# Attention phase: splitting the maxima on GpSimd, copying the output on ScalarE, dealing out the token scatter

## The chip, the cores and the metric

One core of one Trainium2 chip runs one program. The metric is the device time of the whole program in microseconds (us); lower is better. In what follows PE is TensorE, DVE is VectorE, ACT is ScalarE, POOL is GpSimd, and SP is SyncE.

## What is computed

Two transformer layers on x of 8 batches x 512 tokens x 128 features, float32. The change lies in the first layer only:

```
x  = x + attention(layernorm(x)) + experts(layernorm(x))       # layer 1
x  = x + flow_attention(layernorm(x)) + fp4_ffn(layernorm(x))  # layer 2

attention:  16 heads of 8 features, Q, K, V with low-rank additions
            energy = Q K^T / sqrt(8)              per head, 512 x 512
            attn   = softmax(energy), out = attn V, then W_o and bias
experts:    each token goes to 1 of 8 experts (argmax of a router product),
            silu(gate) * up, then down
```

The kernel computes the softmax with true row maxima: first a pass that takes the maximum of every row of energy, then the scores again, transposed, with the negated maximum added by the product itself.

## The kernel before, in words

The program has four blocks one after another, each ended by all engines: a token phase (`token_phase`), the attention (`attention_phase`), the experts (`expert_phase`), and the second layer. The change touches `attention_phase` (L737) alone.

**Tiling.** A batch (n = 0..7) has 4 groups of 4 heads (r = 0..3) and 4 tiles of 128 tokens (t = 0..3): 16 *units*, u = 4r + t. In each unit PE makes four *pairs* (i = 0..3), one for each head of the group: a product for maxima, L823, of the unit that lies 8 units ahead (`AHEAD`), and a product of scores, L841, of this unit. They are 512 columns each, go to banks of PSUM in turns of three (`TURNS`), and use different rows of the array, so the two of a pair run beside each other. DVE reduces each product for maxima to one column of MX (L995); ACT takes exp of each product of scores (L968). A pair can only be issued once the reduction and the exponential of three pairs before are done. After the third and after the fourth pair PE issues half of the products of the exponentials with V of the unit before (`results`, L854, 8 instructions for a half).

**From maxima to scores.** When the four units of a group are reduced, the 128x16 maxima are split into a bfloat16 high part and a rest (`split_maxima`, L1002 and L1004, on DVE, the second waiting for the first). PE turns both parts around (L833, into bank MB), DVE copies them out (L1011, c_MT), and two DMAs of the SP queue (`place_maxima`, L795) put them into rows of the operand Q2. PE waits for these DMAs at the first unit of the group. The split ends units 3, 7, 11 and 15. PE turns in units 6, 8, 12 and 0, after the third pair and ahead of the first half of `results` (`MAXIMA_TURNED`). So the split of unit 3 is wanted three units later, the other three in the very next unit.

**From results to output.** ACT copies the results of a group out of their single bank (L958) once the group is done; the next group's first `results` waits for that copy. PE turns the group (L874) in units 2, 7, 10 and 14 (`GROUP_TURNED`), after each pair one tile; DVE divides by the sums (L1016, L1018). For a whole batch, PE turns the scaled output in unit 3 of the next batch (L882), ACT copies it (L954), PE multiplies by W_o in unit 4 (L890), and DVE adds the product to X in unit 5, after its first reduction (`add_output`, L1025). All these share the bank MB, so they follow each other by semaphores: the turn of unit 6 waits until `add_output` has read it, the turn of unit 7 (L874) until the maxima have been copied out (L1011).

**POOL** computes the tokens' places in a 16-step chain in the first microseconds of the attention (`place_tokens`, L471), then issues 32 indirect DMAs (L783) that scatter the normalised tokens into DRAM, sorted by expert. The expert phase reads them. After that POOL has nothing to do in the attention.

**Start and end.** Ahead of batch 0, PE and DVE go through the maxima of 8 units alone. The splits of groups 0 and 1 fall into this stretch. After batch 7, the last group and the last batch go one step after another through PE, ACT and DVE, and `add_output(7)` is the last instruction of the phase.

Of the kernel before, what the change touches and what calls it, by code (L numbers as in the profile page):

```python
# [10 lines left out]
ALU = mybir.AluOpType  # L11
ACT = mybir.ActivationFunctionType
AX = mybir.AxisListType
ds = bass.ds

P = 128
NB, S, D = 8, 512, 128
TOK = NB * S
TPB = S // P
NT = NB * TPB  # L20
H, HD = 16, 8
QUAD, GRP = 4, 4
# [81 lines left out]
def wait(eng, s, count):  # L104

    if not (isinstance(count, int) and count <= 0):
        eng.wait_ge(s, count)
# [629 lines left out]
def attention_phase(nc, ctx, A, g):  # L737
# [12 lines left out]
    OF = sb("c_OF", [P, S])  # L750
    UNITS = GRP * TPB
# [14 lines left out]
    f_turned, f_copied, y_made, y_added = (sem("c_" + n) for n in ('f_turned', 'f_copied', 'y_made', 'y_added'))  # L766
# [10 lines left out]
    with nc.Block() as block:  # L777
        @block.gpsimd
        def _(pool):
            place_tokens(nc, pool, g)  # L780
            pool.wait_ge(g['cleared'], 16)
            for t in range(NT):
                pool.indirect_dma_start(out=XS[:, :], out_offset=bass.IndirectOffsetOnAxis(ap=SLOT[:, t:t + 1], axis=0),  # L783
                                        in_=XNORM[:, t, :], in_offset=None,
                                        bounds_check=SLOTS - 1, oob_is_err=True).then_inc(scattered, 16)
            pool.wait_ge(scattered, 16 * NT)
# [29 lines left out]
        def _(pe):  # L816
# [9 lines left out]
            def turn_maxima(n, r):  # L826

                pe.wait_ge(mx_split, GRP * n + r + 1)

                wait(pe, o_scaled, GRP * n + r - 2)  # L830
                if r == 2:
                    wait(pe, y_added, n)
                nc.tensor.transpose(PS[0:2 * QUAD * TPB, MB, 0:P // 2].bitcast(BF16), MHL[:, r % 2, :, :, :].rearrange(  # L833
                    "p c j t -> p (c j t)"), identb[:, :]).then_inc(m_turned, 1)
# [116 lines left out]
        def _(act):  # L951
# [3 lines left out]

            def copy_group(n, r):
                act.wait_ge(pv_done, UNITS * n + TPB * (r + 1))
                nc.scalar.copy(OS[:, :], PS[:, OB, :]).then_inc(o_copied, 1)  # L958

            def body(n, par, q, first, last):  # L960
                for u in range(UNITS):
                    r, t = u // TPB, u % TPB
                    for j in range(QUAD):
                        k = QUAD * (UNITS * n + u) + j
                        act.wait_ge(s_made, k + 1)
                        if j == 0:
                            wait(act, pv_done, UNITS * n + u - 1)
                        nc.scalar.activation(PR[:, u % 2, HEAD[j], :], PS[:, SCB + k % TURNS, :], ACT.Exp,  # L968
# [18 lines left out]
            copy_batch(NB - 1)  # L987

        @block.vector
        def _(dve):  # L990
# [6 lines left out]

            def split_maxima(n, r):

                dve.wait_ge(mx_read, QUAD * (UNITS * n + TPB * (r + 1)))  # L1000
                wait(dve, m_turned, GRP * n + r - 1)
                nc.vector.tensor_copy(MHL[:, r % 2, 0, :, :], MX[:, r % 2, :, :]).then_inc(mx_high, 1)  # L1002
                dve.wait_ge(mx_high, GRP * n + r + 1)
                nc.vector.tensor_tensor(MHL[:, r % 2, 1, :, :], MX[:, r % 2, :, :], MHL[:, r % 2, 0, :, :],  # L1004
                                        ALU.subtract).then_inc(mx_split, 1)
# [16 lines left out]
            def add_output(n):  # L1022
                dve.wait_ge(y_made, n + 1)
                x = X[:, ds(n * TPB, TPB), :]
                nc.vector.tensor_tensor(x, PS[:, MB, :].rearrange("p (t d) -> p t d", d=D), x, ALU.add).then_inc(y_added, 1)  # L1025

            def body(n, par, q, first, last):
                for u in range(UNITS):
# [5 lines left out]
                    if u == 5 and not first:  # L1034
                        add_output(n - 1)
# [12 lines left out]
                    if more:  # L1048
                        if t == TPB - 1:
                            split_maxima(mx[0], mx[2] // TPB)  # L1050

            choose_experts(nc, dve, g)
            for u in range(AHEAD):
# [5 lines left out]
                if u % TPB == TPB - 1:  # L1059
                    split_maxima(0, u // TPB)  # L1060
            batches(dve, body)
            scale_group(NB - 1, GRP - 1)
            add_output(NB - 1)
# [616 lines left out]
```

## Time and profile before

| | |
|---|---|
| median of 3 runs | 855.01 us (854.72 to 856.49) |
| profiled execution, its own time | 854.51 us |
| its span on the core | 852.8 us |
| token phase | from 0 to about 69 us |
| attention | about 69 to 475 us |
| experts | about 475 to 585 us |
| second layer | about 585 us to the end |
| busy over the span | PE 85%, DVE 75%, ACT 57%, POOL 19% |

The span and every time of a row below are those of the one profiled execution; 1.7 us of its own time lie around the span. Start times in rows count from the start of the span. A row of the timeline merges neighbouring instructions of one kind: start, length of the whole, engine, line, operation, output <- input with their shapes, their number, and in brackets how long the engine had been idle and on whom it had waited. Bracketed waits of PE are modelled, since matmuls overlap.

### The profile page before, as it was taken

The page shows a single profiled execution, that of the slowest core. Times are in us where ns is not written, and L with a number is a line of the kernel's source. Part 1 is how long each engine was busy: PE and PEld are TensorE (multiplying, and loading weights), DVE is VectorE, ACT ScalarE, POOL GpSimd, SP SyncE. Part 2 cuts the span into 40 slices and gives each one's busy share as a digit, 9 for nine tenths or more (in the row PEclk, how much of TensorE's full clock was granted, in tenths as well). Part 3 has the DMA queues.
Part 4 walks back from the last instruction along what each step waited for, and adds up shares of the span by engine and source line. Part 5 has one row for each costly group of instructions (what it writes and reads, how often), then busy time and mean ns, then how long its engine had stood idle before and what let it go on. Part 6 is the DMA issues. An engine that isn't in the chain of part 4 may idle for free. (4 is left out here: it accounts for less than half of the span.)

```text
span 852.8 us, 14821 instructions
## 1 busy us (share of the span) xinstructions
PE 720.7 (85%) x5292; PEld 388.8 (46%) x5292; DVE 640.1 (75%) x1375; ACT 484.4 (57%) x967; POOL 166.1 (19%) x198
## 2 busy tenths in 40 slices
PE   4566989999999999999999799993678977987895
PEld 2343122333232323323232477772467755865784
DVE  6337999898999899998981256543588888789875
ACT  1331478787888788787878333331345544544561
POOL 4560672000000000000000000003554235334100
PEclk9777699999999999999999999996689988989996
DMA  4226131101110111101000111110000000000000
GB/s 134 80 90 202 56 104 60 47 26 53 30 53 30 52 31 35 48 12 46 26 3 29 35 50 54 54 45 28 13 13 13 13 25 13 20 19 26 2 13 25
DMA packets 39959, 36.37 MB, mean 43 GB/s; under 512 B 5704, under 2 KB 35528, under 8 KB 39888
## 3 DMA queue, kind: packets, MB, share of 16 engines
q1 hardware_dynamic: 31104, 22.56, 8.8%
q10 hardware_dynamic: 6736, 8.67, 3.5%
q0 software_dynamic: 2048, 4.20, 1.6%
q8 instruction: 43, 0.70, 0.3%
q14 instruction: 28, 0.23, 0.1%
HBM read 19.16 MB, written 13.63 MB: 38 GB/s over the span
## 5 line engine op out<-in xcount | busy, mean ns | idle before, releaser
L995 DVE TENSOR_REDUCE c_MX<-PS 128x1 f32<-128x512 f32 x512 | 320.1, 680 | 25.7 <-PE PS L823 24.3
L968 ACT ACTIVATE PR<-PS 128x512 f32<-128x512 f32 x512 | 283.8, 601 | 81.6 <-PE PS L841 78.5
L823 PE MATMUL PS<-K,ARENA 48*128 48x512 bf16 x512 | 186.7, 399 | 18.9 <-DVE c_MX L995 13.4
L841 PE MATMUL PS<-ARENA,K 64*128 64x512 bf16 x512 | 179.9, 389 | 0.0
L854 PE MATMUL PS<-PR,VB 128*32 128x256 f32 x2048 | 164.7, 393 | 1.2 <-ACT PR L968 0.5
L1169 POOL DMA_INDIRECT WALL<-results_sorted,d_slots x32 | 37.1, 1160 | 458.2 <-DVE d_slots L1469 449.7
L823 PEld LDWEIGHTS PS<-K,ARENA 48*128 48x128 bf16 x512 | 44.6, 93 | 164.1 <-DVE c_MX L995 129.2
L854 PEld LDWEIGHTS PS<-PR,VB 128*32 128x32 f32 x2048 | 41.2, 108 | 48.7 <-issue 31.3
L678 DVE TENSOR_TENSOR b_HX<-PS,b_SG 128x352 f32<-128x352 f32 x40 | 21.0, 525 | 54.4 <-ACT b_SG L648 40.5
L600 PE MATMUL PS<-WALL,b_XBT 128*128 x160 | 56.3, 475 | 0.0
L841 PEld LDWEIGHTS PS<-ARENA,K 64*128 64x128 bf16 x512 | 44.1, 93 | 12.1 <-ACT PR L968 6.2
L874 PE MATMUL PS<-ident,c_OS 128*128 128x128 f32 x128 | 41.1, 325 | 3.9 <-DVE c_MT L1011 3.2
L648 ACT ACTIVATE b_SG<-PS 128x352 f32<-128x352 f32 x40 | 18.6, 464 | 36.9 <-PE PS L600 36.9
L1388 ACT COPY WALL<-PS 128x256 f32<-128x256 f32 x32 | 11.9, 372 | 44.8 <-PE PS L1271 44.8
L1271 PE MATMUL PS<-ident,ARENA 128*128 128x128 f32 (+1 forms) x96 | 18.7, 310 | 19.6 <-DVE ARENA L175 19.6
L618 PE MATMUL PS<-WALL,b_HT 128*128 (+1 forms) x240 | 33.4, 275 | 0.5 <-ACT b_YB L653 0.5
L783 POOL DMA_INDIRECT tokens_sorted<-XNORM,SLOT x32 | 31.7, 991 | 10.4 <-issue 9.4
L600 PEld LDWEIGHTS PS<-WALL,b_XBT 128*128 128x128 f32 x160 | 28.0, 195 | 10.2 <-issue 1.0
L874 PEld LDWEIGHTS PS<-ident,c_OS 128*128 128x128 f32 x128 | 17.5, 138 | 32.8 <-issue 31.6
L1286 PE MATMUL PS<-WF,WALL 128*128 128x128 f32 (+1 forms) x192 | 30.7, 302 | 0.6 <-ACT WALL L1389 0.6
L618 PEld LDWEIGHTS PS<-WALL,b_HT 128*128 128x128 f32 (+1 forms) x240 | 29.9, 191 | 0.7 <-issue 0.7
L243 PE MATMUL PS<-ident,XNORM 128*128 128x128 f32 x32 | 7.1, 363 | 26.1 <-POOL XNORM L321 17.5
(225 smaller groups left out, 1158.5 us busy)
## 6 DMA issues: line engine op xcount, KB each, us to landing
WALL<-in_experts ACTq DMA_DIRECT2D x8, 576.0 KB, 3.7
qk_parts<-TURNS SPq DMA_DIRECT2D x8, 512.0 KB, 3.2
ARENA<-qk_parts SPq DMA_DIRECT2D x96, 32.0 KB
K<-qk_parts SPq DMA_DIRECT2D x48, 64.0 KB
tokens_sorted<-zeros ACTq DMA_DIRECT2D x1, 2560.0 KB, 11.4
b_XB<-tokens_sorted SPq DMA_DIRECT2D x40, 64.0 KB, 1.8
results_sorted<-b_YB SPq DMA_DIRECT2D x40, 64.0 KB, 1.5
VB<-V SPq DMA_DIRECT2D x8, 288.0 KB
```

The lines of the kernel that those rows point to most:

```text
L600: mm = nc.tensor.matmul(PS[:, bank + par, 0:I], XBT[:, par, :], WALL[:, ds(e, 1), k:k + I].rearrange("p a i -> p (a i)"), start=True, stop ...
L618: mm = nc.tensor.matmul(PS[:, YBK, 0:D], HT[0:w, lane % 2, c * P:(c + 1) * P], WALL[0:w, ds(e, 1), k:k + P].rearrange("p a h -> p (a h)"), ...
L678: nc.vector.tensor_tensor(HX[:, lane % 2, :], PS[:, UB + lane % 2, 0:I], SG[:, lane % 2, :], ALU.mult).then_inc(h_made, 1)
L783: pool.indirect_dma_start(out=XS[:, :], out_offset=bass.IndirectOffsetOnAxis(ap=SLOT[:, t:t + 1], axis=0), in_=XNORM[:, t, :], in_offset=None,
L823: nc.tensor.matmul(PS[:, k % TURNS, :], Q2[strip, par, r, j % PAIR, t * P:(t + 1) * P], K2[strip, par, r, :], start=True, stop=True).then_ ...
L841: nc.tensor.matmul(PS[:, SCB + k % TURNS, :], K2[strip, par, r, t * P:(t + 1) * P], Q2[strip, par, r, HEAD[i] % PAIR, :], start=True, stop ...
L854: mm = nc.tensor.matmul(PS[32 * j:32 * j + 32, OB, q], VB[:, par, k:k + 32], PR[:, u % 2, j, q], start=(t == 0 and half == 0), stop=(t == ...
L874: tr = nc.tensor.transpose(PS[:, MB, t * P:(t + 1) * P], OS[:, t * P:(t + 1) * P], ident[:, :])
L968: nc.scalar.activation(PR[:, u % 2, HEAD[j], :], PS[:, SCB + k % TURNS, :], ACT.Exp, scale=float(HD) ** -0.5).then_inc(exp_done, 1)
L995: nc.vector.tensor_reduce(MX[:, r % 2, j, t:t + 1], PS[:, k % TURNS, :], AX.X, ALU.max, negate=True).then_inc(mx_read, 1)
L1169: pool.indirect_dma_start(out=YG[:, t, :], out_offset=None, in_=YS[:, :], in_offset=bass.IndirectOffsetOnAxis(ap=slots[:, t:t + 1], axis=0 ...
L1286: mm = nc.tensor.matmul(y, HT[0:w, t % 2, c * P:(c + 1) * P], WF[0:w, (2 * IC + c) * P:(2 * IC + c + 1) * P], start=False, stop=(c == IC - 1))
```

## The change

`split_maxima` leaves DVE and is issued by POOL, for all 32 groups in order (k = 4n + r), with the same two instructions and the same waits. `add_output` is parted: ACT copies the product of W_o from PSUM into a new tile OY in unit 5, ahead of its second exponential (`copy_output`); POOL adds OY to X. The turn of unit 6 waits for ACT's copy now (y_copied), not for the sum; ACT's next copy waits for POOL's sum before. The 32 scatters are issued six at a time, between the splits 1 and 2, 2 and 3, and so on. POOL does the splits 0 and 1 first and `place_tokens` after them. After batch 7, PE's last product is followed by ACT's copy and POOL's sum, for which POOL waits before the phase ends.

```diff
--- before.py
+++ after.py
@@ -748,6 +748,7 @@
     RL = sb("c_RL", [P, TPB, QUAD])
     OT = sb("c_OT", [P, TPB, GRP, QUAD, HD])
     OF = sb("c_OF", [P, S])
+    OY = sb("c_OY", [P, S])
     UNITS = GRP * TPB
     AHEAD = 2 * TPB
     SCB, OB, MB = 3, 6, 7
@@ -763,7 +764,7 @@
     scattered = sem("c_scattered")
     s_made, exp_done, pv_done, o_copied, o_turned, inverted, o_scaled = (sem("c_" + n) for n in (
         's_made', 'exp_done', 'pv_done', 'o_copied', 'o_turned', 'inverted', 'o_scaled'))
-    f_turned, f_copied, y_made, y_added = (sem("c_" + n) for n in ('f_turned', 'f_copied', 'y_made', 'y_added'))
+    f_turned, f_copied, y_made, y_copied, y_added = (sem("c_" + n) for n in ('f_turned', 'f_copied', 'y_made', 'y_copied', 'y_added'))
 
     def batches(eng, body):
 
@@ -777,12 +778,38 @@
     with nc.Block() as block:
         @block.gpsimd
         def _(pool):
-            place_tokens(nc, pool, g)
-            pool.wait_ge(g['cleared'], 16)
-            for t in range(NT):
+            def split_maxima(k):
+                n, r = k // GRP, k % GRP
+                pool.wait_ge(mx_read, QUAD * (UNITS * n + TPB * (r + 1)))
+                wait(pool, m_turned, k - 1)
+                nc.gpsimd.tensor_copy(MHL[:, r % 2, 0, :, :], MX[:, r % 2, :, :]).then_inc(mx_high, 1)
+                pool.wait_ge(mx_high, k + 1)
+                nc.gpsimd.tensor_tensor(MHL[:, r % 2, 1, :, :], MX[:, r % 2, :, :], MHL[:, r % 2, 0, :, :],
+                                        ALU.subtract).then_inc(mx_split, 1)
+
+            def scatter(t):
                 pool.indirect_dma_start(out=XS[:, :], out_offset=bass.IndirectOffsetOnAxis(ap=SLOT[:, t:t + 1], axis=0),
                                         in_=XNORM[:, t, :], in_offset=None,
                                         bounds_check=SLOTS - 1, oob_is_err=True).then_inc(scattered, 16)
+
+            def add_output(n):
+                pool.wait_ge(y_copied, n + 1)
+                x = X[:, n * TPB:(n + 1) * TPB, :]
+                nc.gpsimd.tensor_tensor(x, OY[:, :].rearrange("p (t d) -> p t d", d=D), x, ALU.add).then_inc(y_added, 1)
+
+            AT_ONCE = 6
+            split_maxima(0)
+            split_maxima(1)
+            place_tokens(nc, pool, g)
+            pool.wait_ge(g['cleared'], 16)
+            for k in range(2, GRP * NB):
+                for t in range(min(NT, AT_ONCE * (k - 2)), min(NT, AT_ONCE * (k - 1))):
+                    scatter(t)
+                split_maxima(k)
+                if k % GRP == 2 and k > GRP:
+                    add_output(k // GRP - 1)
+            add_output(NB - 1)
+            pool.wait_ge(y_added, NB)
             pool.wait_ge(scattered, 16 * NT)
 
         @block.sync
@@ -829,7 +856,7 @@
 
                 wait(pe, o_scaled, GRP * n + r - 2)
                 if r == 2:
-                    wait(pe, y_added, n)
+                    wait(pe, y_copied, n)
                 nc.tensor.transpose(PS[0:2 * QUAD * TPB, MB, 0:P // 2].bitcast(BF16), MHL[:, r % 2, :, :, :].rearrange(
                     "p c j t -> p (c j t)"), identb[:, :]).then_inc(m_turned, 1)
 
@@ -953,6 +980,11 @@
                 act.wait_ge(f_turned, n + 1)
                 nc.scalar.copy(OF[:, :], PS[:, MB, :]).then_inc(f_copied, 1)
 
+            def copy_output(n):
+                act.wait_ge(y_made, n + 1)
+                wait(act, y_added, n)
+                nc.scalar.copy(OY[:, :], PS[:, MB, :]).then_inc(y_copied, 1)
+
             def copy_group(n, r):
                 act.wait_ge(pv_done, UNITS * n + TPB * (r + 1))
                 nc.scalar.copy(OS[:, :], PS[:, OB, :]).then_inc(o_copied, 1)
@@ -965,6 +997,8 @@
                         act.wait_ge(s_made, k + 1)
                         if j == 0:
                             wait(act, pv_done, UNITS * n + u - 1)
+                        if u == 5 and j == 1 and not first:
+                            copy_output(n - 1)
                         nc.scalar.activation(PR[:, u % 2, HEAD[j], :], PS[:, SCB + k % TURNS, :], ACT.Exp,
                                              scale=float(HD) ** -0.5).then_inc(exp_done, 1)
                     if t == 0 and r > 0:
@@ -985,6 +1019,7 @@
             batches(act, body)
             copy_group(NB - 1, GRP - 1)
             copy_batch(NB - 1)
+            copy_output(NB - 1)
 
         @block.vector
         def _(dve):
@@ -995,15 +1030,6 @@
                 nc.vector.tensor_reduce(MX[:, r % 2, j, t:t + 1], PS[:, k % TURNS, :], AX.X, ALU.max,
                                         negate=True).then_inc(mx_read, 1)
 
-            def split_maxima(n, r):
-
-                dve.wait_ge(mx_read, QUAD * (UNITS * n + TPB * (r + 1)))
-                wait(dve, m_turned, GRP * n + r - 1)
-                nc.vector.tensor_copy(MHL[:, r % 2, 0, :, :], MX[:, r % 2, :, :]).then_inc(mx_high, 1)
-                dve.wait_ge(mx_high, GRP * n + r + 1)
-                nc.vector.tensor_tensor(MHL[:, r % 2, 1, :, :], MX[:, r % 2, :, :], MHL[:, r % 2, 0, :, :],
-                                        ALU.subtract).then_inc(mx_split, 1)
-
             def copy_maxima(n, r):
                 dve.wait_ge(m_turned, GRP * n + r + 1)
                 wait(dve, m_placed, 16 * M_DMAS * (GRP * n + r))
@@ -1019,11 +1045,6 @@
                                         RL[:, :, :].unsqueeze(3).to_broadcast([P, TPB, QUAD, HD]),
                                         ALU.mult).then_inc(o_scaled, 1)
 
-            def add_output(n):
-                dve.wait_ge(y_made, n + 1)
-                x = X[:, ds(n * TPB, TPB), :]
-                nc.vector.tensor_tensor(x, PS[:, MB, :].rearrange("p (t d) -> p t d", d=D), x, ALU.add).then_inc(y_added, 1)
-
             def body(n, par, q, first, last):
                 for u in range(UNITS):
                     r, t = u // TPB, u % TPB
@@ -1031,8 +1052,6 @@
                     mx = ahead(n, par, u)
                     if more:
                         maximum(*mx, 0)
-                    if u == 5 and not first:
-                        add_output(n - 1)
                     if u == 5 and first:
                         name_blocks(nc, dve, g)
                     if more:
@@ -1045,10 +1064,6 @@
                         scale_group(n, r - 1)
                     if u == GROUP_TURNED[0] and not first:
                         scale_group(n - 1, GRP - 1)
-                    if more:
-                        if t == TPB - 1:
-                            split_maxima(mx[0], mx[2] // TPB)
-
             choose_experts(nc, dve, g)
             for u in range(AHEAD):
                 for j in range(QUAD):
@@ -1056,11 +1071,8 @@
                 if u == TPB:
                     copy_maxima(0, 0)
                     count_blocks(nc, dve, g)
-                if u % TPB == TPB - 1:
-                    split_maxima(0, u // TPB)
             batches(dve, body)
             scale_group(NB - 1, GRP - 1)
-            add_output(NB - 1)
 def second_layer_phase(nc, ctx, A, g, out):
```

## Rows read from the trace of the kernel before

**Rows 1.** Busy us by stretch: length, PE, PEld, DVE, ACT, POOL, PEclk, DMA share, GB/s.

```profile
188.30:235.20 46.90, 44.96 (x418) 14.72 (x416) 43.59 (x86) 37.76 (x70) 0.00 (x0) 1.00 0.13 38
```

**Rows 2.** Timeline of batch 2, units 5 to 7.

```profile
204.74 4.00 ACT L968 ACTIVATE PR<-PS 128x512 f32<-128x512 f32 x7
...
205.16 0.68 DVE L1025 TENSOR_TENSOR X<-PS,X 128x512 f32<-128x512 f32 x1
...
205.75 4.27 DVE L995 TENSOR_REDUCE c_MX<-PS 128x1 f32<-128x512 f32 x7
...
207.09 0.39 PE L823 MATMUL PS<-K,ARENA 48*128 48x512 bf16 x1 [0.21 <-DVE c_MX L995]
...
208.60 0.39 PE L823 MATMUL PS<-K,ARENA 48*128 48x512 bf16 x1
...
209.94 0.20 DVE L1011 COPY c_MT<-PS 32x128 bf16<-32x128 bf16 x1
...
210.29 0.30 PE L874 MATMUL PS<-ident,c_OS 128*128 128x128 f32 x1 [0.40 <-DVE c_MT L1011]
```

**Rows 3.** Timeline of batch 2, units 12 and 13.

```profile
224.78 0.17 DVE L1002 CAST c_MHL<-c_MX 128x16 bf16<-128x16 f32 x1
...
224.81 0.39 PE L823 MATMUL PS<-K,ARENA 48*128 48x512 bf16 x1
...
225.09 2.48 DVE L995 TENSOR_REDUCE c_MX<-PS 128x1 f32<-128x512 f32 x4
...
225.22 0.23 PE L833 MATMUL PS<-identb,c_MHL 128*32 128x128 bf16 x1
...
226.85 0.59 ACT L958 COPY c_OS<-PS 128x512 f32<-128x512 f32 x1
...
227.02 0.39 PE L823 MATMUL PS<-K,ARENA 48*128 48x512 bf16 x1
...
227.62 0.39 PE L823 MATMUL PS<-K,ARENA 48*128 48x512 bf16 x1 [0.21 <-DVE c_MX L995]
```

**Rows 4.** Timeline of batch 2, units 7 to 9.

```profile
212.67 0.69 DVE L995 TENSOR_REDUCE c_MX<-PS 128x1 f32<-128x512 f32 x1 [0.44 <-PE PS L823]
...
213.77 0.17 DVE L1002 CAST c_MHL<-c_MX 128x16 bf16<-128x16 f32 x1
...
214.06 2.48 DVE L995 TENSOR_REDUCE c_MX<-PS 128x1 f32<-128x512 f32 x4
...
216.60 0.39 PE L823 MATMUL PS<-K,ARENA 48*128 48x512 bf16 x1 [0.21 <-DVE c_MX L995]
...
216.91 0.42 PE L854 MATMUL PS<-PR,VB 128*32 128x256 f32 x4
```

**Rows 5.** Timeline, places and scatter: DVE's last step, then POOL's.

```profile
87.97 0.42 DVE L468 TENSOR_REDUCE r_nblk<-r_over 128x8 f32<-128x256 f32 x1
...
88.46 0.19 POOL L483 COPY r_ends<-r_nblk 128x8 f32<-128x8 f32 x1 [25.33 <-DVE r_nblk L468]
88.71 0.19 POOL L486 COPY r_ends<-r_ends 128x1 f32<-128x1 f32 x1
88.98 0.21 POOL L487 TENSOR_TENSOR r_ends<-r_ends 128x7 f32<-128x7 f32 x1
...
96.44 0.98 POOL L783 DMA_INDIRECT tokens_sorted<-XNORM,SLOT  x1 [0.31 <-issue]
```

**Rows 6.** Groups of instructions of POOL over the span: a sum of 128x512.

```profile
L1190 POOL TENSOR_TENSOR X<-X,brow 128x512 f32<-128x512 f32 x8 | 10.1, 1267 | 25.5 <-DVE TURNS L1517 25.5
```

**Rows 7.** Timeline ahead of batch 0.

```profile
88.31 7.26 DVE L995 TENSOR_REDUCE c_MX<-PS 128x1 f32<-128x512 f32 x12
...
95.90 2.48 DVE L995 TENSOR_REDUCE c_MX<-PS 128x1 f32<-128x512 f32 x4
```

**Rows 8.** Busy time, columns as in the first group, around the start of batch 0.

```profile
95.00:102.00 7.00, 6.80 (x37) 1.42 (x37) 5.91 (x12) 4.71 (x8) 5.48 (x6) 0.50 0.21 66
```

**Rows 9.** Timeline of the end of the phase.

```profile
474.35 0.69 DVE L1025 TENSOR_TENSOR X<-PS,X 128x512 f32<-128x512 f32 x1 [2.58 <-PE PS L890]
```

## The prediction

> **What bounds the kernel now.** First the busy time by stretch. From batch 1 on, a batch takes 46.9 us: PE is busy 44.96, DVE 43.59, ACT 37.76 and POOL nothing [rows 1] (batches 1 to 6 read alike, batch 7 is a little shorter). The clock is at its upper level, 2.4 GHz, throughout. No engine is free enough for "the bound" to be one engine; PE and DVE share it by turns. Then the timeline of one batch, for the places where PE waits for DVE; the amounts that it brackets are modelled, since matmuls overlap, so I reckon with starts. In units with transposes (2, 3, 4, 7, 10, 14) PE has extra work, DVE stands idle between reductions, and nothing taken from DVE counts. In the others DVE reduces without a gap, at (4.27 - 0.69) / 6 = 0.597 us each, and a pair of PE starts only when the reduction three before is over [rows 2 to 4]. What is taken from DVE counts there, until PE, or ACT, is the next to be late.
>
> **Units 5 to 7, the sum leaves DVE.** Now L1025 starts at 205.16, the next reduction at 205.75, then seven reductions without a gap, the copy of the maxima at 209.94, and PE, idle for it 0.40, turns the group at 210.29 [rows 2]. Without the sum DVE is 0.59 earlier. ACT gets a copy at the same place. ACT also runs seven exponentials without a gap from 204.74, (4.00 - 0.60) / 6 = 0.57 each [rows 2]. A copy takes 0.59 by itself, like L958 [rows 3], and some 0.5 of pitch, so the third exponential of unit 5 goes from 204.74 + 2 x 0.57 = 205.88 to about 206.37, is done at 206.97, and lets the pair start that DVE lets start at 207.09 now. So most of DVE's gain in unit 6 is taken by ACT; PE gains 0.1 and issues the pair of 208.60 at 208.50. Its product reaches DVE some 0.43 later, at 208.93, where the reduction now begins at 209.33 (0.61 ahead of the copy at 209.94, DVE being behind). So the copy of the maxima, and with it L874, comes 0.40 earlier. Unit 7 is PE's own, so it keeps that. Batches 1 to 7: 7 x 0.40 = 2.8 us. Bounds: 0 if ACT takes all, 0.50 if nothing (0.40 idle and 0.1). In batch 0 other work of DVE (`name_blocks`) stands at this place, and nothing is gained.
>
> **The splits of units 11 and 15.** In unit 12, where the split of unit 11 falls, the last reduction ends at 224.74 (the cast that waits for it starts at 224.78), the next starts at 225.09; without the split it would start at 224.65, 0.09 ahead of that end, as reductions overlap. So DVE gains 0.44. PE issued its third pair at 224.81 and turns the maxima at 225.22, right after the split; it could not turn before 225.12, since what follows a pair starts 0.31 behind it, as at 216.60 to 216.91 [rows 3, 4]. POOL must answer: a hop DVE to POOL (88.39 to 88.46, 0.07), a copy and a gap (88.71 to 88.98, 0.27), a sum of two 128x16 operands (0.21 for 7 columns, so 0.22), and a hop to PE, taken as the same 0.07 [rows 5]. That makes 0.63, with a second wait ahead 0.65: the turn comes at 224.74 + 0.65 = 225.39, **0.17 later than now**. PE sits idle and everything behind it in its queue is 0.17 later: both halves of `results`, the pairs, ACT's exponentials. Three products wait for DVE, so DVE does not run dry. The next place where DVE holds PE is the third pair of unit 13, at 227.62; DVE would allow it 0.44 earlier, at 227.18, PE at 227.02 + 0.22 + 0.17 = 227.41, and the `results` behind it wait for ACT's copy L958 of the bank, now 226.85 to 227.44, then 227.61, so they can start at 227.41 + 0.31 = 227.72 instead of 227.62 + 0.31 = 227.93. Gain, rounded, 0.22. The split of unit 15 has the same pattern; both exist in batches 0 to 6 (batch 7 takes no new maxima in its second half): 14 x 0.22 = 3.1 us. Bounds: 0.44 if POOL answers as fast as DVE, and nothing if its chain takes 0.87 instead of 0.65. For that its sum would have to take 0.44; the nearest row above is 1.27, for 512 columns [rows 6], and between the two 16 columns are (1.27 - 0.21) x 9 / 505 = 0.02 above the one for 7, so I stay at 0.22 to 0.23, near the row that it is nearest to.
>
> **The split of unit 7.** Here DVE scales a group between the last reduction (212.67 to 213.36) and the split (213.77), so POOL starts earlier than DVE does now and answers at 214.01, ahead of DVE's 214.15. Only the split's place on DVE goes, at most 213.77 to 214.06, 0.29, and the pair at 216.60 waits for DVE [rows 4]. I take 0.25, in 8 batches: 2.0 us; bounds 0 and 0.29. The split of unit 3 is followed by PE's heavy units and wanted three units later: nothing.
>
> **Ahead of batch 0.** Here DVE alone sets the pace, and twice a split stands between reductions (the second from 95.57 to 95.90, where the pitch would give 95.48) [rows 7]: 0.9 us for the two. But until about 102 us PE runs at 0.50 of its clock, 1.2 GHz, after long waits for DVE, and is busy 6.80 of 7.00 us [rows 8]. If the clock comes up at the same moment, part of the 0.9 is spent on slow work. I take 0.6; bounds 0.1 and 0.9.
>
> **The end.** Now DVE's sum runs 474.35 to 475.04 and ends the phase for all engines [rows 9]. Afterwards ACT's copy (0.59), a hop of 0.07 and POOL's sum (1.27, the mean of L1190) [rows 6] stand there: 1.93 instead of 0.69, **+1.2 us**; bounds +0.9 and +1.6. In the other batches POOL's sum has units 5 and 6 before it, and is hidden: the next split is at the end of unit 7. The copy's own wait for that sum is 46 us old.
>
> **The scatter.** A scatter keeps POOL 1.28 us (0.98 and 0.30 of issue), six 7.7, while splits are 46.9 / 4 = 11.7 apart. The first six start late, since `place_tokens` now follows split 1: placing to the second scatter takes 88.46 to 96.44, 8.0 us [rows 5], so from about 95.4 to 103.4, and the sixth is over near 109.5. Split 2 waits for it, but is wanted only in unit 6, three units after its maxima. The next six are over near 117.3; split 3 is due near 118.6. So POOL is free each time, and the last scatter, near 165 us instead of 135, is long before the experts at 475. Cost nothing; with that cover gone, the delay of one split, once, under 2 us. SP's queue gets the maxima as early as now relative to the unit that needs them, as both ends of unit 6 move together.
>
> **Sum.** 2.8 + 3.1 + 2.0 + 0.6 - 1.2 = 7.3 us less than this execution's own 854.5 (852.8 of span and 1.7 around it): 847.2. The median of the runs shown is 0.5 above that execution, so the forecast is **847.7 us**.
>
> **Rivals.** (a) *POOL answers late, slower than before.* At the 14 turns each 0.1 us of POOL's chain beyond 0.65 costs 1.4 us, and beyond about 0.95 the 8 others pay too. From a chain of 1.1 us the change loses; at 1.35 (two operations of 0.55 instead of 0.2) it is 14 x (0.87 - 1.35) + 8 x (0.25 - 0.40) + 2.2 = 5.7 us slower, 860.7. For it: POOL's durations are rough, and no row shows POOL between DVE and PE within a batch. Against it: its chained small operations run at 0.27 each [rows 5]. The Trainium skill (GPSIMD Engine Reference, Engine selection) says to keep elementwise work on VectorE, since GpSimd takes about twice as long with two inputs. The trace agrees for the large sum, 1.27 against 0.68 [rows 2, 6]. 0.07.
> (b) *The turns swallow the splits*, a chain near 0.87: the 3.1 goes, 850.8. 0.13.
> (c) *ACT becomes the bound of units 5 to 7*: its copy holds the pairs as long as DVE's sum did, the 2.8 goes, 850.5. For it: ACT is without a gap there [rows 2]. 0.14.
> (d) *The change does not do what it says*: PE's 44.96 of 46.9 is the real bound and DVE's relief turns into DVE's idle time. Then only the start and the end move: +0.6, 855.6. 0.07.
> (e) *More*: the chain answers within DVE's time and ACT's copy costs nothing: 14 x 0.44 + 8 x 0.29 + 7 x 0.50 + 0.9 - 0.9 = 12.0, 843.0. 0.08.
> The forecast has 0.51.
>
> **Numbers.** A measurement of this kernel tells 0.2% (1.7 us) from no change. Faster: the forecast, (b), (c) and (e), 0.86. Same: (d), 0.07. Slower: (a), 0.07. The range leaves out (a), (d) and half of (e), 0.18, and takes in (b) and (c) together with a longer end: 844.5 to 852.5.
>
> **What would show it.** DVE's reductions of unit 12 follow those of unit 11 without a gap. The wait of L833 for POOL's MHL appears at about 0.2 to 0.3 us, 14 times or somewhat more. A batch takes 46.9 - 0.40 - 0.44 - 0.25 = 45.8 us. The end of PE's last product is 1.9 us ahead of the phase's end. L874 of unit 7 still waits for L1011, but by less. The forecast is wrong if L833 waits 0.6 us or more, or if the batch stays above 46.5.

## The result and the profile after

The changed kernel takes 851.74 us (median of 20 runs, 848.5 to 858.3) against 855.24 of the kernel before (20 runs, 852.0 to 857.6): a ratio of 0.9964 [0.9948 to 0.9979], 3.1 us. That is inside the range, but the forecast of 847.7 promised more than twice as much. The profiled execution has a span of 849.9 us, 2.9 less than that of before. So the question is where the rest went.

**Within a batch.** The busy time of batch 2 stands first (columns as in [rows 1]).

```profile
184.03:229.67 45.64, 44.52 (x418) 14.76 (x416) 42.03 (x77) 37.56 (x71) 2.92 (x9) 1.00 0.13 39
```

It takes 45.64 where [rows 1] has 46.90 (46.92 from first exponential to first exponential). DVE is busy 1.56 less, POOL 2.92 more, and the batch is shorter than the 45.8 forecast. By units: units 5 to 7 fall from 9.12 to 8.52 us (0.59 less; forecast 0.40), units 8 and 9 from 4.98 to 4.75 (0.23; forecast 0.25), units 12 and 13 and units 0 and 1 by 0.23 each (forecast 0.22 each).

Timeline of units 5 and 6 of batch 2, after, in answer to [rows 2] (reductions are now L1030, exponentials L1002, the copy of the maxima L1037):

```profile
199.73 4.87 DVE L1030 TENSOR_REDUCE c_MX<-PS 128x1 f32<-128x512 f32 x8 [0.84 <-PE PS L850]
...
200.41 0.59 ACT L986 COPY c_OY<-PS 128x512 f32<-128x512 f32 x1
...
200.87 3.63 ACT L1002 ACTIVATE PR<-PS 128x512 f32<-128x512 f32 x7
...
201.08 1.27 POOL L798 TENSOR_TENSOR X<-c_OY,X 128x512 f32<-128x512 f32 x1 [4.75 <-ACT c_OY L986]
...
204.52 0.20 DVE L1037 COPY c_MT<-PS 32x128 bf16<-32x128 bf16 x1
```

Eight reductions now run through. ACT's seven exponentials behind its copy take 3.63 us, so (3.63 - 0.60) / 6 = 0.51 each. In [rows 2] they stood at 0.57, also without a gap: that was the pace at which DVE let the pairs out, not ACT's own. ACT had 0.06 in hand at each of them and made up for its copy.

Timeline of unit 12 of batch 2, after, in answer to [rows 3] (the turn of the maxima is L860):

```profile
216.62 4.87 DVE L1030 TENSOR_REDUCE c_MX<-PS 128x1 f32<-128x512 f32 x8
...
219.16 0.39 PE L850 MATMUL PS<-K,ARENA 48*128 48x512 bf16 x1
...
219.17 0.20 POOL L785 CAST c_MHL<-c_MX 128x16 bf16<-128x16 f32 x1 [10.66 <-DVE c_MX L1030]
219.45 0.22 POOL L787 TENSOR_TENSOR c_MHL<-c_MX,c_MHL 128x16 bf16<-128x16 f32 x1
...
219.72 0.23 PE L860 MATMUL PS<-identb,c_MHL 128*32 128x128 bf16 x1 [0.16 <-POOL c_MHL L787]
```

The reductions pass the end of unit 11 without a gap. POOL starts at 219.17, its two operations are 0.28 apart, and PE turns at 219.72, 0.05 behind the second. From the start of the cast that is 0.55 where [rows 3] has 225.22 - 224.78 = 0.44. The last reduction ends at 219.10, so with the hop of 0.07 ahead of the cast the chain is 0.62, against the 0.63 to 0.65 of the forecast. The waits over the attention (us in total, times, the longest), after, and the second one of the kernel before:

```profile
PE PS L860 <- POOL c_MHL L787: 2.3, 14, 0.2
PE PS L901 <- DVE c_MT L1037: 0.4, 1, 0.4
```

```profile
PE PS L874 <- DVE c_MT L1011: 3.2, 8, 0.4
```

PE waits 14 times for POOL, 0.16 each; the prediction's sign was 0.2 to 0.3. The 0.40 that L874 (now L901) waited in [rows 2] is gone but for one case, where the prediction had expected a part of it to stay.

**The end of the attention.** Timeline behind the last batch, after:

```profile
461.28 1.16 PE L917 MATMUL PS<-SW,c_OF 128*128 128x128 f32 x8 [0.68 <-ACT c_OF L981]
462.47 0.58 ACT L986 COPY c_OY<-PS 128x512 f32<-128x512 f32 x1 [1.25 <-PE PS L917]
463.13 1.26 POOL L798 TENSOR_TENSOR X<-c_OY,X 128x512 f32<-128x512 f32 x1 [26.44 <-ACT c_OY L986]
467.53 3.27 SPq L559 DMA_DIRECT2D b_XB<-tokens_sorted  x6
```

The chain is as forecast until POOL's sum is over at 464.39. But the experts' first load leaves at 467.53. What stands between is not a busy instruction, so no group shows it; the instructions of the line that ends the phase do (duration in ns, start):

```profile
L778 POOLq DRAIN  x1: 2680/2680/2680, 464.6 to 464.6; - x1
```

The same instruction of the kernel before:

```profile
L777 POOLq DRAIN  x1: 2675/2675/2675, 137.8 to 137.8; - x1
```

POOL's drain at the end of a phase takes 2.68 us. Before, POOL was through with the attention at 137.8 and nobody saw it. Now POOL ends the phase and all engines wait for it. From the start of PE's last product (the last of its eight) to the first load it is 5.37 us instead of 1.29.

**Behind the attention.** Windows of the experts and of the second layer, of the kernel before:

```profile
475.33:584.69 109.36, 97.87 (x560) 74.86 (x561) 50.62 (x137) 38.34 (x121) 0.00 (x0) 0.98 0.17 49
584.69:852.80 268.11, 205.54 (x1233) 165.50 (x1233) 205.83 (x455) 121.81 (x244) 93.44 (x95) 0.85 0.06 17
```

and of the changed kernel:

```profile
467.53:577.66 110.13, 99.24 (x560) 75.57 (x561) 50.60 (x137) 38.32 (x121) 0.00 (x0) 0.96 0.17 49
577.66:849.86 272.20, 208.16 (x1233) 165.61 (x1233) 206.54 (x455) 121.74 (x244) 93.30 (x95) 0.84 0.06 16
```

The same instructions in the same number, and still 0.8 and 4.1 us more. In both it is the granted clock that is lower (0.98 to 0.96, 0.85 to 0.84) and PE that is busy longer. So of what the attention gave, 4.9 us were given back in code that the change doesn't touch. (The token phase, also untouched, was 1.6 shorter in this execution. It lies between 69.6 and 72.8 us in the profiles of this study, whatever the kernel, so I compare kernels by stage. That also means that a difference of 1 or 2 us between two single profiles of the whole says nothing about the change.)

### The profile page after: what moved, and what is told of

It is laid out like the page before. It is cut to its first block and busy times, and to the rows that moved or that the text cites. A ratio compares the mean times of both kernels' runs of the same rounds, so it can differ in the third digit from the quotient of the medians.

```text
span 849.9 us, 14838 instructions
## 1 busy us (share of the span) xinstructions
PE 720.2 (85%) x5292; PEld 389.2 (46%) x5292; DVE 627.6 (74%) x1303; ACT 483.1 (57%) x975; POOL 188.9 (22%) x270
## 5 line engine op out<-in xcount | busy, mean ns | idle before, releaser
L1030 DVE TENSOR_REDUCE c_MX<-PS 128x1 f32<-128x512 f32 x512 | 318.7, 682 | 29.6 <-PE PS L850 27.5
L1002 ACT ACTIVATE PR<-PS 128x512 f32<-128x512 f32 x512 | 280.0, 609 | 73.3 <-PE PS L868 71.2
L850 PE MATMUL PS<-K,ARENA 48*128 48x512 bf16 x512 | 181.2, 399 | 11.6 <-DVE c_MX L1030 5.2
L868 PE MATMUL PS<-ARENA,K 64*128 64x512 bf16 x512 | 175.9, 389 | 0.0
L785 POOL CAST c_MHL<-c_MX 128x16 bf16<-128x16 f32 x32 | 6.3, 197 | 269.1 <-DVE c_MX L1030 269.1
L901 PE MATMUL PS<-ident,c_OS 128*128 128x128 f32 x128 | 41.1, 325 | 2.1 <-ACT c_OS L990 0.7
L901 PEld LDWEIGHTS PS<-ident,c_OS 128*128 128x128 f32 x128 | 17.6, 138 | 31.0 <-issue 29.8
```

Source lines behind the costliest of these rows:

```text
L850: nc.tensor.matmul(PS[:, k % TURNS, :], Q2[strip, par, r, j % PAIR, t * P:(t + 1) * P], K2[strip, par, r, :], start=True, stop=True).then_ ...
L868: nc.tensor.matmul(PS[:, SCB + k % TURNS, :], K2[strip, par, r, t * P:(t + 1) * P], Q2[strip, par, r, HEAD[i] % PAIR, :], start=True, stop ...
L901: tr = nc.tensor.transpose(PS[:, MB, t * P:(t + 1) * P], OS[:, t * P:(t + 1) * P], ident[:, :])
L1030: nc.vector.tensor_reduce(MX[:, r % 2, j, t:t + 1], PS[:, k % TURNS, :], AX.X, ALU.max, negate=True).then_inc(mx_read, 1)
```

## The experiments

Stages of the profiled executions (us): the attention from DVE's first reduction to the experts' first load; a batch as the mean of batches 1 to 6; the tail from the last product of W_o to that load; the experts to DVE's copy of the slots; the second layer to the end. "Low" is the time in the second layer at the lower clock, (1 - granted clock) x 2 x length, worked out from the unrounded records. "Whole" is ratio x 855.2 - 855.2, "behind" is whole less the attention's difference from 403.9: what a kernel lost outside its attention by the medians. It takes the attention from one profile and the whole from all runs, and holds the token phase too, so it is good to 1 or 2 us only.

| kernel | attention | batch | tail | experts | second layer | low | ratio [95%] | whole | behind |
|---|---|---|---|---|---|---|---|---|---|
| before | 403.9 | 46.92 | 1.29 | 109.4 | 268.1 | 80 | 1 | 0 | 0 |
| changed | 397.8 | 45.64 | 5.37 | 110.1 | 272.2 | 87 | 0.9964 [0.9948, 0.9979] | -3.1 | +3.1 |
| again | 397.8 | 45.64 | 5.37 | 110.8 | 277.9 | 97 | 0.9970 [0.9946, 0.9994] | -2.6 | +3.5 |
| e2_last_sum_dve | 393.7 | 45.64 | 1.30 | 109.3 | 268.0 | 80 | 0.9898 [0.9877, 0.9918] | -8.7 | +1.6 |
| e3_splits_alone | 398.6 | 46.23 | 1.45 | 110.0 | 278.1 | 97 | 1.0024 [1.0006, 1.0042] | +2.1 | +7.4 |
| e4_output_alone | 399.8 | 46.31 | 1.28 | 109.6 | 274.4 | 90 | 1.0002 [0.9978, 1.0026] | +0.2 | +4.3 |
| e5_turned_later | 398.0 | 46.19 | 1.45 | 110.1 | 269.7 | 82 | 0.9966 [0.9933, 0.9998] | -2.9 | +3.0 |
| e6_after_fourth_pair | 391.5 | 45.24 | 1.45 | 110.0 | 269.7 | 82 | 0.9878 [0.9852, 0.9904] | -10.4 | +2.0 |

**The tail.** Theory: the tail is 4.1 us longer because POOL ends the phase, and most of that is its drain. Rival: the sum on POOL itself, or the experts' start. The first kernel takes only the last sum back to DVE, on the changed kernel:

```
-            add_output(NB - 1)
-            pool.wait_ge(y_added, NB)
+            pool.wait_ge(y_added, NB - 1)
...
-            copy_output(NB - 1)
...
+            dve.wait_ge(y_made, NB)
+            x = X[:, (NB - 1) * TPB:NB * TPB, :]
+            nc.vector.tensor_tensor(x, PS[:, MB, :].rearrange("p (t d) -> p t d", d=D), x, ALU.add).then_inc(y_added, 1)
```

> As changed, but the sum for the last batch is DVE's, straight from PSUM, as before. Drain theory: from PE's last product to the experts' first load it takes 1.3 us again instead of 5.4, since POOL's drain of 2.68 us then lies ahead of that time, beside other work; the whole is 3.5 to 4.5 us shorter than the changed kernel in the median. Rival (the end costs only copy and sum, and the drain follows any last POOL work at any place): the end shrinks by 1.2 us, or the whole by under 2.

The tail is 1.30 and the batches are unchanged; 846.25 us (843.1 to 847.4, six runs), 5.5 less than the changed kernel. That is more than the 3.5 to 4.5 expected and than the 4.1 of the tail; the profile has the experts 0.8 and the second layer 4.2 shorter as well. POOL's drain is still there, but early:

```profile
L778 POOLq DRAIN  x1: 2742/2742/2742, 437.3 to 437.3; - x1
```

It takes 2.74 us although the last scatter was issued some 280 us ago, at 158.8, so it isn't the scatter's data that it waits for. What makes it long? The next kernel keeps the sum on POOL and leaves the scatter out (the experts then work on zeros):

```
-                for t in range(min(NT, AT_ONCE * (k - 2)), min(NT, AT_ONCE * (k - 1))):
-                    scatter(t)
-            pool.wait_ge(scattered, 16 * NT)
```

> The changed kernel with the 32 indirect DMAs of the scatter left out, so the experts work on zeros (that part of the result is not computed); the products of the experts are issued as before. If the 2.68 us of POOL's drain at the end of the phase belong to its indirect DMAs, the drain is under 0.3 us and the experts' first load follows 2.6 us earlier (2.8 after PE's last product instead of 5.4). Rival (the drain belongs to any operation of POOL shortly ahead): 2.7 us still.

The tail is 2.72: the 5.37 without the drain. (The whole, 854.89 us in one run, is no shorter, with a second layer of 275.1.)

```profile
L778 POOLq DRAIN  x1: 43/43/43, 467.8 to 467.8; - x1
```

So the long drain belongs to a phase in which POOL has issued indirect DMAs. The kernel before has the same contrast: 140 ns at the end of its token phase, which has none, against 2,675. Without the scatter batch 0 takes 45.34 us and the later ones 45.64, with it 45.30 and 45.64: dealing it out costs the batches nothing.

**The parts alone.** Theory: each part brings its own share of a batch. Rival: only the two together free PE. First the splits on POOL, output and sum as before:

```
-                if k % GRP == 2 and k > GRP:
-                    add_output(k // GRP - 1)
...
-                        if u == 5 and j == 1 and not first:
-                            copy_output(n - 1)
...
+                    if u == 5 and not first:
+                        add_output(n - 1)
```

> Splits on POOL and the scatter dealt out, but the sum of every batch left on DVE. If the terms of the sum add up: a batch takes 46.92 - 3 x 0.23 = 46.2 us, the end takes 1.3 us, POOL's drain is off the path, and the attention is some 5.5 us shorter than before. Rival (the two parts share one gain, since both relieve DVE): the batch is 45.7 or less, or stays above 46.6.

Then the output and its sum moved, the splits left on DVE (and the scatter as before):

```
-                split_maxima(k)
...
+                    if more:
+                        if t == TPB - 1:
+                            split_maxima(mx[0], mx[2] // TPB)
```

> Splits on DVE and the scatter as before; ACT copies and POOL adds the output of batches 0 to 6, DVE adds that of batch 7. If the terms add up: a batch takes 46.92 - 0.59 = 46.33 us, all of it in units 5 to 7, and the attention is some 4 us shorter than before. My prediction's figure for ACT's share would give 46.52. Rival (ACT's copy holds the pairs as DVE's sum did): 46.9.

A batch takes 46.23 and 46.31: 0.69 and 0.61 less than before, together 1.30, and the whole change gives 1.28. The parts add up and the rival falls. Units 5 to 7 take 8.52 with the output moved alone and 9.12 with the splits moved alone. But in time of the whole, neither is faster than before: the splits alone are 2.1 us slower, with an attention 5.3 shorter. No theory of the attention explains that.

**How close the turns are.** The forecast said that each 0.1 of POOL's chain costs 0.1 at each of two turns a batch. The cast is made twice, the second waiting for the first:

```
+                pool.wait_ge(mx_high, 2 * k + 1)
+                nc.gpsimd.tensor_copy(MHL[:, r % 2, 0, :, :], MX[:, r % 2, :, :]).then_inc(mx_high, 1)
+                pool.wait_ge(mx_high, 2 * k + 2)
-                pool.wait_ge(mx_high, k + 1)
```

> The changed kernel with POOL's first operation of each split done twice, so its chain is 0.27 us longer. By the prediction's reckoning each of the 14 close turns is 0.27 later and units 12 and 13 lose all of that (5.12 to 5.39), as do units 0 and 1; units 8 and 9 lose nothing, since POOL had time to spare there: a batch 45.64 + 0.54 = 46.18 us. Rival (PE's lateness is taken up by the products that wait): 45.64 to 45.8.

A batch takes 46.15, 0.51 more: 0.26 at each of the two turns for an operation whose pitch is 0.28. Units 8 and 9 stay at 4.75: the split of unit 7 has room. (856.59 us, one run; second layer 272.4.) So the turn is tight. Two kernels move it, both on top of the last sum on DVE. One by a unit:

```
-    MAXIMA_TURNED = (0, 6, 8, 12)
+    MAXIMA_TURNED = (1, 6, 8, 13)
```

> Last sum on DVE, and PE turns the maxima of the splits of units 11 and 15 one unit later (units 13 and 1 instead of 12 and 0), so POOL's answer is long there. In the changed kernel units 12 and 13 take 2.95 + 2.17 = 5.12 us, of which PE waits for the split some 0.2 to 0.3. Theory (the turn's wait is what is left of the split's cost): the two take 4.85 to 4.95, a batch 45.2 to 45.3 instead of 45.64, and the attention is some 3 us shorter than with the last sum on DVE alone (393.7). Rival (ACT's copy of the bank and PE's work are just behind): the batch stays within 0.1 of 45.64. The whole depends on the second layer's clock as well, so the attention's own length is the measure.

A miss: the batch takes 46.19, 0.55 more than the changed kernel. Units 12 and 13 do gain (4.94 instead of 5.12), but unit 14 takes 3.92 instead of 3.46, and so does unit 2. These are the units in which PE turns a group's results, which needs the same bank, so it must wait until DVE has copied out the maxima turned just before: PE waits 15 times for that copy, 0.41 each, instead of once. The other moves the turn by one pair only, from behind the third to behind the fourth, and ahead of the second half of `results`:

```
-                        if u == MAXIMA_TURNED[r] and i == 2 and not (last and r == GRP - 1):
+                        if u == MAXIMA_TURNED[r] and i == (3 if r in (0, GRP - 1) else 2) and not (last and r == GRP - 1):
```

> Last sum on DVE; the maxima of the splits of units 11 and 15 are turned in units 12 and 0 as in the changed kernel, but after the fourth pair instead of the third, some 0.9 us later, so that POOL's split is over and no group's transposes are near. Theory (PE's wait for the split is what is left of its cost): PE does not wait for POOL's MHL there, units 12 and 13 take 4.85 to 4.95 us instead of 5.12, a batch 45.2 to 45.3, the attention 390.5 to 391.5 us instead of 393.7. Rival (ACT's copy of the results' bank is as late): 5.1 as now.

A batch takes 45.24, and the kernel 844.64 us (842.8 to 845.5), a ratio of 0.9878: the best of the study, 7 us below the changed kernel. Most of the 7 is the last sum on DVE: against that kernel alone (846.25) the attention is 2.2 us shorter, while the intervals of the two wholes overlap. Its timeline in unit 12:

```profile
219.54 0.20 POOL L785 CAST c_MHL<-c_MX 128x16 bf16<-128x16 f32 x1 [10.65 <-DVE c_MX L1028]
219.82 0.22 POOL L787 TENSOR_TENSOR c_MHL<-c_MX,c_MHL 128x16 bf16<-128x16 f32 x1
219.85 0.64 PE L880 MATMUL PS<-PR,VB 128*32 128x256 f32 x8
220.43 0.39 PE L849 MATMUL PS<-K,ARENA 48*128 48x512 bf16 x1
...
220.75 0.23 PE L859 MATMUL PS<-identb,c_MHL 128*32 128x128 bf16 x1
```

POOL's split is over at 220.04; PE does half of `results` and a pair meanwhile and turns at 220.75, with no wait.

**What the clock does behind the attention.** Is the second layer's length a matter of chance, or of the kernel? The kernel before and the changed one, once more each:

> The kernel before once more, for the second layer's share of what differs between executions. Clock theory: attention 403.9 us again; if the clock comes up some 26 us after the copy of the slots again, the second layer takes 267.5 to 270 us and the experts about 109.4; if it comes up at another moment, another length. Rival (the second layer of the kernel before differs freely): 271 us or more with the clock coming up at 26.

> The changed kernel once more, unaltered, to see what repeats. Theory A (all of the shortfall is inside the change: the attention and its end): the stretch from the first gather slots copied to the end of the program is again about 272 us. Theory B (the shortfall behind the attention is the TensorE clock granted in the second layer, which differs from execution to execution): attention batches again 45.64 us each and POOL's drain at the phase's end again 2.68 us, to the hundredth, but the second layer's length differs from 272.2 by 1 us or more, and by about half of the difference in its time at the lower clock.

The kernel before reads nearly the same, its second layer 268.05 (268.11 before) and the clock coming up 25.99 us after the copy of the slots (26.05 before). The changed kernel had an attention equal within 0.1 us, and a second layer of 277.9 instead of 272.2:

```profile
579.69:857.59 277.90, 213.53 (x1233) 170.43 (x1233) 205.57 (x455) 121.81 (x244) 93.30 (x95) 0.83 0.06 16
```

The 277.9 belongs to a rare kind of execution: of the 32 runs of the changed kernel 28 took 848.5 to 854.0 us, at a mean granted clock of 0.915 to 0.920, and four, this one among them, 858.3 to 859.4, at 0.908 to 0.910. The splits alone have such executions in 5 of 12 runs, the turn a unit later in 3, the last sum on DVE and the turn behind the fourth pair in none of their six runs each. So in a median of a few runs their share counts too.

Over the 14 profiles of the study, the second layer's length follows its time at the lower clock, by 0.55 us for each us (correlation 0.99). The two are not independent, as that time is a part of the length. How such time arises can be seen by the same instructions in both kernels. Before, where the second layer's clock comes up:

```profile
611.25 0.76 PE L1258 MATMUL PS<-WF,WALL 128*128 128x352 f32 x2
...
614.07 1.04 PE L1243 MATMUL PS<-WALL,a_QF 128*128 128x16 f32 x8 [1.04 <-POOL a_KF L1198]
...
616.32 0.76 PE L1258 MATMUL PS<-WF,WALL 128*128 128x352 f32 x2
```

and its granted clock in slices of 3 us (the third column from the end):

```profile
610.00:613.00 3.00, 3.00 (x17) 2.32 (x15) 1.34 (x2) 0.40 (x1) 2.83 (x3) 0.88 0.01 3
613.00:616.00 3.00, 1.96 (x19) 1.96 (x19) 0.47 (x1) 2.33 (x3) 0.85 (x2) 1.00 0.00 0
616.00:619.00 3.00, 3.00 (x20) 2.37 (x19) 2.58 (x12) 1.51 (x3) 0.56 (x2) 1.00 0.00 0
```

The changed kernel at the same place:

```profile
603.49 0.76 PE L1270 MATMUL PS<-WF,WALL 128*128 128x352 f32 x2
...
607.02 1.04 PE L1255 MATMUL PS<-WALL,a_QF 128*128 128x16 f32 x8 [1.74 <-POOL a_KF L1210]
...
609.48 1.38 PE L1270 MATMUL PS<-WF,WALL 128*128 128x352 f32 x2
```

```profile
603.00:606.00 3.00, 2.28 (x14) 1.57 (x13) 1.29 (x2) 0.85 (x3) 2.83 (x3) 1.00 0.00 0
606.00:609.00 3.00, 1.98 (x18) 2.01 (x19) 0.54 (x2) 1.66 (x2) 0.79 (x2) 1.00 0.00 0
609.00:612.00 3.00, 3.00 (x9) 2.00 (x8) 2.10 (x10) 1.05 (x2) 0.61 (x2) 0.51 0.01 3
```

The clock came up 24.55 us after the copy of the slots instead of 26.05, so a little earlier in the work. PE was through with its products sooner, while POOL let it go on at the same moment, 29.4 us after the copy in both, so it stood idle 1.74 us instead of 1.04. Then the clock fell to 1.2 GHz, where in the kernel before it stayed at 2.4, and the next pair of products (L1270, L1258 before) took 1.38 us instead of 0.76.

If the length hangs on where the clock's changes fall in this work, an idle stretch ahead of the second layer should move it by more, or less, than itself. Two kernels put one on the kernel before, ahead of `copy_slots(0)`: 6 and 8 memsets of DVE, each waiting for the one before.

```
+            for i in range(6):
+                nc.vector.memset(idle[:, :], 0.0).then_inc(idled, 1)
+                dve.wait_ge(idled, i + 1)
```

> The kernel before, with DVE kept idle by six chained small memsets (about 1.5 us, to be read from the trace) ahead of the second layer's first instruction. Nothing else changes. Clock theory (the second layer's length depends on where in its work the moments fall at which TensorE's clock changes; in the profiles so far, from the copy of the slots to the clock's coming up it was 26.05 and 26.02 us with 268.1 and 268.0 us of second layer, 24.55 with 272.2, 23.90 and 23.96 with 277.9 and 278.1, 23.31 with 274.4): with the idle time the clock comes up some 24.5 us after the copy, the second layer takes 271 to 274 us instead of 268.1, and the whole is 4 to 8 us longer than before, though only 1.5 were added. Rival (the second layer's length is chance, or hangs on what POOL or ACT did ahead of it): 268 as before, the whole 1.5 longer.

> The same with eight memsets, about 2 us. Clock theory: the clock comes up about 24 us after the copy, and the second layer takes 275 to 279 us, the whole 8 to 13 us longer than before. Rival: 268 and 2 longer.

1.46 us of idle time cost 2.3 us (0.27% [0.11, 0.43], 858.42 us), and its profile has a second layer of 272.7, inside the expected 271 to 274. The whole is below the expected 4 to 8, and its interval, 0.9 to 3.7 us, holds the 1.5 of the rival. About 1.97 us of idle time cost 7.1 (0.83% [0.51, 1.14], 862.43 us), 4.4 to 9.8 by the interval. Half a us more of idle time costs almost 5 more, so the time behind it doesn't stay fixed. But the 7.1 is below the expected 8 to 13, and the second kernel's profile had a second layer of 269.9, below the expected 275 to 279: that kernel's nine runs fall into two heaps, 856 to 858 us at a mean granted clock of 0.920, and 862 to 867 at 0.910 to 0.916, and the profiled execution, 856.0, is of the lower. The long ones have the lower clock, but no profile shows where in them it fell. The reverse, the same six memsets on the changed kernel:

> The changed kernel, with six small memsets of DVE, about 1.5 us, ahead of the second layer (the twin that did not come to a run). Clock theory: the second layer becomes shorter than the changed kernel's 272 to 278 us by more than the idle time adds, 267 to 271, and the whole is 1 to 6 us shorter than the changed kernel, in spite of 1.5 us of added idle time. Rival: 1.5 us longer than the changed kernel.

In the profile the second layer came to 269.9, 2.3 less than in the changed kernel. The whole stood at 852.80 (0.9965 [0.9946, 0.9984]), where 1 to 6 us less than without the idle time were expected: a miss in the whole. The ratios lie 0.1 us apart, with about 2 us of doubt, so the rival's 1.5 longer isn't excluded.

## Why the prediction was half right

**What held.** The mechanism of the splits, step by step: no gap in DVE's reductions, a chain of 0.62 through POOL, 14 waits (of 0.16, somewhat under the 0.2 to 0.3 given as a sign), the turn as the limit (shown by the cast made twice), 0.23 for each of the three splits. The scatter cost the batches nothing (shown by leaving it out). Without the end, the attention is 403.9 - 393.7 = 10.3 us shorter (e2_last_sum_dve; from the unrounded stages), where the terms for it sum to 8.5.

**Units 5 to 7, too small.** 0.59 a batch instead of 0.40, 1.3 us in all. The step "ACT runs seven exponentials without a gap, 0.57 each" took DVE's pace for ACT's. The row of after gives 0.51 for ACT by itself. Batch 0, for which the sum had the splits alone, gained 1.24; less the three splits, 0.69, that leaves 0.55. Of this 0.40 lie in unit 5, where `name_blocks` holds DVE. It isn't the output's: the splits alone gain the same there, the output alone nothing. Ahead of batch 0 came 0.46 instead of 0.6. So 8.5 + 1.3 + 0.55 - 0.14 make 10.2 of the 10.3 that were measured.

**The end, the step that failed.** "1.93 instead of 0.69, +1.2" counted the copy, the hop and the sum, and they came as said (0.58, 0.08, 1.26). It left out what POOL does once it ends a phase: 2.68 us of drain, which the kernel before shows at 137.8, where it was hidden. The end cost +4.1, outside the bounds of +0.9 to +1.6. Shown twice: the last sum on DVE takes the tail to 1.30, no indirect DMA takes it to 2.72. The Trainium skill (GPSIMD Engine Reference, Engine selection) says to use VectorE for elementwise work, with GpSimd about twice as slow for two inputs. Here 1.26 against 0.68 for the sum agrees. The larger part of the price was not in the instruction at all.

**That the phases behind keep their time, the second step that failed.** It was not written as a step, the sum just assumed it. By the profile the experts took 0.8 and the second layer 4.1 more; by the medians 3.1 us were lost behind the attention. For the experts the profiles show the place: in the kernel before the clock falls 2.3 us after their first load and is up again at 5.7; in the changed one it falls 1.9 us ahead of that load and comes up 8.4 after it, 8.4 us of the experts' work at the lower clock instead of 3.4. The long tail isn't needed for this. The three kernels with a tail of 1.45 have it too: there the clock falls 2.2 to 2.6 us ahead of the load, which lengthens their tail (with the splits alone the eight products of W_o take 1.86 us instead of 1.16), and their experts take 110.0 to 110.1. The kernel with a tail of 1.30 has the clock and the 109.3 of before. For the second layer it is shown that its length goes with its time at the lower clock, and that about 2 us of idle time in front of it cost more than themselves, 4.4 to 9.8. That exactly this makes the 7.4 of the splits alone, and which length of attention is a lucky one, is argued, not shown, and stays open, as does why the clock falls where it does: each of the three probes missed at least one of its numbers, all three that of the whole.

The sum for the attention was -7.3, measured -6.2. Of the 4.2 us between the -7.3 and the -3.1 of the whole, 1.1 lie in the attention (the end 2.9 worse, the batches 1.8 better), and what was lost behind it makes 3.1. That 851.74 lies inside the range is luck: the range reached up to 852.5 for late turns (b) and a slow ACT (c), neither of which came. What lengthened the time instead were POOL's drain and the phases behind, two terms that the prediction didn't have, and batches better than forecast took a part of them back.

## What to carry to other kernels

When work moves to an engine, ask which engine now ends the phase, and look up what that engine does at the end of a phase where nobody waits for it yet; keep GpSimd out of the last chain of a phase in which it has issued indirect DMAs. An engine without a gap isn't at its own pace: compare its pitch with the one of the engine that feeds it. And judge a change of under one per cent by the lengths of its own stages as well as by the median, as later stages can give back or add several us by the clock alone; a hop that just fails to hide (the turn behind the third pair) is worth a try one place later.

## What the runs showed of the hardware

- POOL's drain at the end of the attention takes 2.68 to 2.80 us where POOL has issued indirect DMAs in it, up to 280 us ago, and 0.04 where they are left out. In the second layer, which has indirect DMAs of its own, it takes 3.34 to 4.09, hidden behind other work; at the end of the token phase, which has none, 0.14.
- Small operations on POOL are quick: 0.20 for a cast and 0.22 for a sum of 128x16, 0.28 from the one to the next, and PE follows 0.05 behind. The large sum took POOL 1.26 against DVE's 0.68; at this size the difference is small, as DVE's split took 0.17 for each.
- The same second layer takes 268 to 278 us in 14 profiles, and its length goes with its time at TensorE's lower clock (80 to 97 us); 1.46 us of idle time ahead of it cost the kernel before 2.3 us, 1.97 us cost it 7.1.
